# Probabilities transposed by VectorE and moved by DMA, context product in plain fp32

### What is the reference?

```python
# x 1x128x256, ctx 1x2048x128, H = 16 heads, D = 128
q = (layernorm(x) @ Wq).reshape(B, Sq, H, D)
k = (ctx @ Wk).reshape(B, Skv, H, D)
v = (ctx @ Wv).reshape(B, Skv, H, D)
q, k = rmsnorm(q, gq), rmsnorm(k, gk)
attn = softmax(einsum('bqhd,bkhd->bhqk', q, k) * scale)
x = x + einsum('bhqk,bkhd->bqhd', attn, v).reshape(B, Sq, H * D) @ Wo
x = x + gated_layer(layernorm(x))
x = x + experts(layernorm(x))
```

### Which lines change?

TensorE's transposes of the probabilities and both halves are gone. VectorE transposes 32x32 blocks of a head's probabilities from one SBUF tensor to another, 512 keys at a time. When the fourth head of a group is through, SyncE moves the blocks to their partitions with DMAs from SBUF to SBUF: 64 in a group, each from 32 partitions to 32 partitions with runs of 512 bytes, 64 KB in all. TensorE then multiplies the context by them in plain fp32, one product for a tile. The norms' rows have three buffers for two, and their loads stand between the moves in SyncE's program. A group's context product starts two slots later than before, and for the last two groups ScalarE takes a fourth of VectorE's share of the key squares. GpSimd no longer splits the context into halves. The diff, cut:

```diff
     TOP_K = 4
+    RB = 3
     HI = DI // 2
-    PT = 3
+    QB = 32
+    NQ = 4
+    KQ = KT // NQ
     WS = 5
...
     S_AT = 2 * UNITS
-    C_AT = S_AT + UNITS + 2
+    C_LAG = 4
+    T_LAG = 6
+    C_AT = S_AT + UNITS + C_LAG
     SLOTS = C_AT + G * UNITS
...
-    ctx_hi = at("ctx_hi", [P, KT, C], 0, F32R)
-    ctx_lo = at("ctx_lo", [P, KT, C], 8, F32R)
+    ctx_sb = at("ctx_sb", [P, KT, C], 0)
...
     u_hi = at("u_hi", [C, H, T], 48, F32R)
     u_lo = at("u_lo", [C, H, T], 56, F32R)
-    prob = [at(f"prob{i}", [T, GH, NKEY], 64 + 32 * i) for i in range(2)]
-    rbc = [at(f"rbc{i}", [P, NKEY], 128 + 8 * i) for i in range(2)]
+    prob = [at(f"prob{i}", [T, NKEY], kb) for i, kb in enumerate((8, 152))]
+    turned_sb = at("turned_sb", [P, KT, P // QB, GH, QB], 64)
+    pT = at("pT", [P, KT, P // QB, GH, QB], 96)
+    rbc = [at(f"rbc{i}", [P, NKEY], 128 + 8 * i) for i in range(RB)]
     rk_rows = nc.dram_tensor("rk_rows", [H, NKEY], F32)
...
 
...
-            for g in range(G):
+            def norm_rows(g):
 
                 sp.wait_ge(rkT_ready, g + 1)
                 sp.dma_start(rk_rows[GH * g:GH * g + GH, :].rearrange("h (t p) -> (h t) p", p=P),
@@ -353,24 +350,54 @@
                     sp.dma_start(dt_sb[:, :], dt.rearrange("(a e) -> a e", a=1).to_broadcast([P, DI])).then_inc(ld_dt, 16)
                     for n in range(DI // P):
                         sp.dma_start(dt_c[:, n:n + 1], dt[P * n:P * n + P].rearrange("(p a) -> p a", a=1)).then_inc(ld_dt, 16)
-                if g == 0:
-                    sp.wait_ge(pre_v, CTX_V)
-                    sp.wait_ge(ctx_lo_done, 4)
-                sp.wait_ge(rows_out, 16 * (g + 1))
-                for j in range(GH):
-                    h = GH * g + j
-                    if h >= 2:
-                        sp.wait_ge(sr_done, NC * (h - 1))
-                    sp.dma_start(rbc[h % 2][:, :], rk_rows[h:h + 1, :].to_broadcast([P, NKEY])).then_inc(rbc_ld[h % 2], 16)
+
+            def norm_row(h):
+
+                if h % GH == 0:
+                    sp.wait_ge(rows_out, 16 * (h // GH + 1))
+                if h >= RB:
+                    sp.wait_ge(sr_done, NC * (h - RB + 1))
+                sp.dma_start(rbc[h % RB][:, :], rk_rows[h:h + 1, :].to_broadcast([P, NKEY])).then_inc(rbc_ld[h % RB], 16)
+
+            def probs_across(g, n):
+
+                sp.wait_ge(blocks_turned, NQ * (GH * g + GH - 1) + n + 1)
+                if g > 0:
+                    sp.wait_ge(c_done, KT * (g - 1) + KQ * (n + 1))
+                t0, t1 = KQ * n, KQ * n + KQ
+                for a in range(P // QB):
+                    for b in range(P // QB):
+                        src = turned_sb[QB * a:QB * a + QB, :, :, :, :].rearrange("k t b j q -> k t b (j q)")
+                        dst = pT[QB * b:QB * b + QB, :, :, :, :].rearrange("k t a j q -> k t a (j q)")
+                        sp.dma_start(dst[:, t0:t1, a, :], src[:, t0:t1, b, :]).then_inc(pT_ld[n], 16)
+
+            norm_rows(0)
+            for h in range(RB):
+                norm_row(h)
+            for g in range(G):
+                if g > 0:
+                    probs_across(g - 1, 0)
+                    probs_across(g - 1, 1)
+                norm_row(GH * g + RB)
+                if g > 0:
+                    probs_across(g - 1, 2)
+                    probs_across(g - 1, 3)
+                if g < G - 1:
+                    norm_rows(g + 1)
+                    for h in range(GH * (g + 1), GH * (g + 1) + RB):
+                        norm_row(h)
 
             sp.wait_ge(sr_done, H * NC)
             load_experts(sp, 0)
+            for n in range(NQ):
+                probs_across(G - 1, n)
             load_experts(sp, 1)
-            sp.wait_ge(t_done, 3 * KT)
+            for n in range(NQ):
+                sp.wait_ge(pT_ld[n], PT_INC * G)
             down_v = down_proj.rearrange("e i d -> (e i) d").rearrange("(c p) d -> p c d", p=P)
             for c0, c1 in ((0, EC // 2), (EC // 2, EC)):
                 sp.dma_start(dww[:, c0:c1, :], down_v[:, c0:c1, :]).then_inc(ld_dw, 16)
-            sp.wait_ge(t_done, G * KT + 1)
+            sp.wait_ge(c_done, G * KT)
             load_experts(sp, 2)
             sp.wait_ge(x3_ready, 1)
             sp.dma_start(out[0, :, :], x3[:, :]).then_inc(stored, 16)
...
@@ -588,41 +607,19 @@
                 three_passes(s_bank[n % 3][:, :], u_hi[:, h, :], u_lo[:, h, :],
                              ctxT_hi[:, c0], ctxT_lo[:, c0]).then_inc(s_done, 1)
 
-            def turn_probs(m):
+            def times_ctx(m):
                 g, kt = m // KT, m % KT
                 if m == 0:
                     pe.wait_ge(pre_a, by(RW0, "a"))
-                    pe.wait_ge(rkT_ready, 2)
-                if kt == 0 and g < G - 1:
-                    pe.wait_ge(p_ready, GH * (g + 1))
-                if g == G - 1 and kt % (KT // EXP_PARTS) == 0:
-                    pe.wait_ge(p_ready, H + kt // (KT // EXP_PARTS))
-                if m >= 2:
-                    pe.wait_ge(lo_done, m - 1)
-                for j in range(GH):
-                    last = nc.tensor.transpose(t_home(m, j), prob[g % 2][:, j, kt * P:kt * P + P], ident[:, :])
-                    if j == GH - 1 or m == G * KT - 1 and j == GH // 2 - 1:
-                        last.then_inc(t_done, 1)
-
-            def times_ctx(m):
-                g, kt = m // KT, m % KT
-                if kt == 0 and 0 < g < G - 1:
-                    pe.wait_ge(oT_ready, g)
+                    pe.wait_ge(pre_v, by(RW0, "v"))
+                if kt == 0 and g == 2:
+                    pe.wait_ge(oT_ready, 1)
                 if kt == 0 and g == G - 1:
                     pe.wait_ge(sr_done, H * NC)
-                if m == 0:
-                    pe.wait_ge(ctx_lo_done, 4)
-
-                parts = ((0, HALF), (HALF, 2 * HALF)) if m == G * KT - 1 else ((0, 2 * HALF),)
-                for n, (c0, c1) in enumerate(parts):
-                    pe.wait_ge(lo_done, m + n + 1)
-                    pe.wait_ge(hi_done, m + n + 1)
-                    hi, lo, dst = pT_hi[:, m % PT, c0:c1], pT_lo[:, m % PT, c0:c1], c_bank(g)[:, c0:c1]
-                    nc.tensor.matmul(dst, ctx_hi[:, kt, :], hi, start=(kt == 0), stop=False)
-                    nc.tensor.matmul(dst, ctx_lo[:, kt, :], hi, start=False, stop=False)
-                    last = nc.tensor.matmul(dst, ctx_hi[:, kt, :], lo, start=False,
-                                            stop=(kt == KT - 1 and n == len(parts) - 1))
-                last.then_inc(c_done, 1)
+                if kt % KQ == 0:
+                    pe.wait_ge(pT_ld[kt // KQ], PT_INC * (g + 1))
+                nc.tensor.matmul(c_bank(g)[:, :], ctx_sb[:, kt, :], pT[:, kt, :, :, :].rearrange("p a j q -> p (a j q)"),
+                                 start=(kt == 0), stop=(kt == KT - 1)).then_inc(c_done, 1)
...
                 act.wait_ge(nmax_ready, h + 1)
-                row = prob[(h // GH) % 2][:, h % GH, :]
+                row = prob[h % 2][:, :]
                 nc.scalar.activation(row, row, ACT.Exp, bias=nmax[:, h:h + 1],
...
                     if 0 <= cu < G * UNITS:
                         m = 2 * cu + half
-                        act.wait_ge(t_done, m + 1)
-                        if m >= PT:
-                            act.wait_ge(c_done, m - PT + 1)
-                        if m < G * KT - 1:
-                            nc.scalar.activation(pT_hi[:, m % PT, :], t_bank[m % 2][:, :], ACT.Copy).then_inc(hi_done, 1)
-                        else:
-                            nc.scalar.activation(pT_hi[:, m % PT, 0:HALF], t_bank[m % 2][:, 0:HALF],
-                                                 ACT.Copy).then_inc(hi_done, 1)
-                            act.wait_ge(t_done, m + 2)
-                            nc.scalar.activation(pT_hi[:, m % PT, HALF:], bank[3][:, 0:HALF], ACT.Copy).then_inc(hi_done, 1)
                         if m % KT == 1 and m > KT:
                             leave_ctx(m // KT - 1)
-                    if half == 1 and su > 0 and su % 2 == 0 and su < G * UNITS:
+                    if half == 0 and su > 0 and su % 2 == 0 and su < G * UNITS:
                         exp_head(su // 2 - 1)
...
@@ -1103,20 +1092,29 @@
 
                 h, c = u // 2, 2 * (u % 2) + c2
                 n = NC * h + c
-                g, j = h // GH, h % GH
                 dve.wait_ge(s_done, n + 1)
-                dve.wait_ge(rbc_ld[h % 2], 16 * (h // 2 + 1))
-                if j == 0 and g >= 2:
-                    dve.wait_ge(t_done, KT * (g - 2) + (c + 1) * BANK // P)
+                dve.wait_ge(rbc_ld[h % RB], 16 * (h // RB + 1))
+                if h >= 2:
+                    dve.wait_ge(blocks_turned, NQ * (h - 2) + c + 1)
                 c0 = slice(c * BANK, c * BANK + BANK)
-                nc.vector.tensor_tensor_reduce(out=prob[g % 2][:, j, c0], in0=s_bank[n % 3][:, :],
```

(98 more changed lines are left out.)

### What did one profiled run look like?

The page is one execution under the profiler, slowest core; times in us unless marked ns, Lnnn a source line. Parts: engine busy times, 40 slices in busy tenths (PEclk is TensorE's granted clock), DMA queues, the critical chain, the costliest instruction groups (busy, mean ns, idle before and its releaser), DMA issues.

```text
span 254.8 us, 4109 instructions
## 1 busy us (share of the span) xinstructions
PE 247.0 (97%) x1271; PEld 200.7 (79%) x1271; DVE 178.6 (70%) x485; ACT 162.6 (64%) x497; POOL 37.1 (15%) x109
## 2 busy tenths in 40 slices
PE   6999999999999999999999999999999989999995
PEld 5765768788888888888888888888888655988884
DVE  0875785798887876886866978667558686676631
ACT  3676987677788666556663585657547835876522
POOL 3630274233025000215000000000000100000000
PEclk9999999999999999999999999999999999999999
DMA  6999300844443403413455134059996800000000
GB/s 191 400 378 349 112 0 6 332 166 165 170 168 165 166 15 157 165 40 126 168 150 225 21 147 166 3 156 379 375 350 179 293 3 0 0 0 3 3 0 21
DMA packets 21349, 37.64 MB, mean 148 GB/s; under 512 B 2368, under 2 KB 17744, under 8 KB 18896
## 3 DMA queue, kind: packets, MB, share of 16 engines
q1 hardware_dynamic: 21184, 37.13, 40.6%
q10 hardware_dynamic: 144, 0.26, 0.3%
HBM read 37.12 MB, written 0.26 MB: 147 GB/s over the span
## 4 chain that ended last, share of the span: by engine, by line
PE 87%; POOL 4%; DVE 3%; DMA 2%; issue 2%; ACT 1%; SPq 0%; DVEq 0%; POOLq 0%; ACTq 0%
PE bank L603 11%; PE bank L498 11%; PE bank L500 11%; PE bank L499 11%; PE bank L623 6%; PE bank L621 6%; PE bank L622 6%; PE bank L780 5%; PE bank L540 3%; PE bank L751 3%; PE bank L752 3%; PE bank L753 3%; PE bank L662 2%; DMA ctx_sb<-in_ctx 2%; PE bank L650 1%
## 5 line engine op out<-in xcount | busy, mean ns | idle before, releaser
L901 ACT ACTIVATE pT_hi<-bank 128x512 fp32r<-128x512 f32 x63 | 37.2, 596 | 38.6 <-PE bank L603 38.5
L1156 DVE TENSOR_TENSOR pT_lo<-bank,pT_hi 128x512 fp32r<-128x512 f32 x63 | 43.4, 690 | 24.0 <-ACT pT_hi L901 23.2
L1112 DVE CUSTOM_DVE_ANT_0 prob<-bank,rbc 128x512 f32<-128x512 f32 x64 | 43.2, 685 | 1.6
L920 ACT ACTIVATE bank<-bank 128x128 f32<-128x128 f32 x128 | 34.2, 268 | 13.6 <-PE bank L500 13.2
L603 PE MATMUL bank<-ident,prob 128*128 128x128 f32 x256 | 38.3, 272 | 0.0
L603 PEld LDWEIGHTS bank<-ident,prob 128*128 128x128 f32 x256 | 31.5, 140 | 8.2 <-DVE pT_lo L1156 0.5
L1095 DVE BATCH_NORM_STATS2 bn<-bank 128x6 f32<-128x128 f32 x128 | 28.4, 284 | 11.6 <-PE bank L500 11.6
L621 PE MATMUL bank<-pT_hi,ctx_hi 128*128 128x512 f32 (+1 forms) x65 | 30.5, 470 | 0.0
L853 ACT ACTIVATE prob<-prob,nmax 128x2048 f32<-128x2048 f32 x15 | 30.0, 1999 | 0.0
L498 PE MATMUL bank<-wk_hi,ctxT_hi 128*128 128x512 f32 x64 | 28.0, 438 | 0.0
L498 PE MATMUL bank<-ctxT_hi,u_hi 128*128 128x512 f32 x64 | 25.6, 399 | 0.0
(11 more groups left out here) (171 smaller groups left out, 437.2 us busy)
## 6 DMA issues: line engine op xcount, KB each, us to landing
rbc<-rk_rows SPq DMA_DIRECT2D x16, 1024.0 KB, 4.4
dww<-in_L_ffn_down_proj SPq DMA_DIRECT2D x2, 1792.0 KB, 13.6
guw<-in_L_ffn_gate_proj SPq DMA_DIRECT2D x4, 672.0 KB, 5.7
guw<-in_L_ffn_up_proj SPq DMA_DIRECT2D x4, 672.0 KB, 7.0
wq_sb<-in_L_xattn_Wq SPq DMA_DIRECT2D x1, 2048.0 KB, 10.4
wo<-in_L_xattn_Wo SPq DMA_DIRECT2D x1, 2048.0 KB, 18.8
ctx_sb<-in_ctx SPq DMA_DIRECT2D x4, 256.0 KB, 5.0
wv<-in_L_xattn_Wv SPq DMA_DIRECT2D x1, 1024.0 KB, 13.3
```

The lines of the kernel that those rows point to most:

```text
L901: nc.scalar.activation(pT_hi[:, m % PT, :], t_bank[m % 2][:, :], ACT.Copy).then_inc(hi_done, 1)
L920: last = nc.scalar.activation(kj, kj, ACT.Square, accum_out=ssq[:, g, j, t:t + 1])
L1112: nc.vector.tensor_tensor_reduce(out=prob[g % 2][:, j, c0], in0=s_bank[n % 3][:, :], in1=rbc[h % 2][:, c0], scale=1.0, scalar=-3.0e38, op0 ...
L1156: nc.vector.tensor_tensor(out=pT_lo[:, m % PT, :], in0=t_bank[m % 2][:, :], in1=pT_hi[:, m % PT, :].bitcast(F32), op=ALU.subtract).then_in ...
```

### How fast was the old version?

| | |
|---|---|
| median of 3 runs | 256.58 us (255.75 to 257.36) |
| the profiled execution: time, span | 256.55 us, 254.8 us |
| busy: PE, PEld, DVE, ACT, POOL | 247.0, 200.7, 178.6, 162.6, 37.1 us |
| granted TensorE clock | 1.000 |
| PE busy, 103 to 167 us / 167 to 195 us | 64.00 / 28.00 us |
| DVE busy, the same stretches | 48.95 / 18.93 us |
| q1, the queue of SyncE and its share of the 16 DMA engines | 37.13 MB, 40.6% |
| a 1,024 KB row of norms, issue to landing | 4.4 us |
| the norms' write to HBM (32 KB) | 1.8 us |

### What happened to the run time?

New time over old: 1.444, so slower.

The changed kernel takes 370.19 us (369.62 to 372.06, 4 runs) and the kernel before, on the same chips, 256.74 us (255.75 to 257.36, 4 runs): 1.444 times as long, 95% interval 1.439 to 1.449.

A forecast was written before the change was run, and what follows sets the result against it. The prediction took SyncE's unhidden transfer issues to set a group cycle of about 43 us, where TensorE needs 25. Context ending near 245 us plus an unchanged 60 us was given as about 303 us, range 267 to 332.

The forecast's parts named there:

- What bounded the kernel before: Attention stage: TensorE never idle between 103 and 195 us; transpose groups start 1.83 us apart with scores, 1.13 us without.
- The computing part: TensorE's context product: fp32 at 0.86 us replaces 1.13 us per key tile, saving 0.27 us on 64 tiles, 17 us.
- The block transpose: VectorE: it replaces the subtraction at about 0.69 us, so a later group's slot stays near 3.1 us.
- The forecast's case for the other side: Transfers issue in under 0.15 us, side by side; context ends near 183 us, kernel 243 us; faster by over 1%: 0.06.
- The cost of an issue: SyncE's queue: 64 transfers per group, one after another, at 0.4 us each, 26 us per group, not hidden.
- the forecast's own terms: Whole kernel: context ends near 245 us instead of 195, the remaining 60 us unchanged, about 303 us.
- The cycle of the groups: Groups 1 and 2: 26 us issues, some 3 us landing and norm row, 4.75 slots of 3.1 us; about 43 us.
- the last group's transfers: After the last scores, near 210 us: 64 transfers stand bare for 26 us, behind expert loads.
- The last four products: End of the context on TensorE: four products after the last landing stand bare, 3.4 us.

### Why the forecast had the direction right and the size wrong

The forecast was 303 us, 267 to 332; 370.2 us were measured, for 256.7 before.

**The main cause.** The probabilities' blocks cross the partitions in 256 transfers, and the one queue that issues them spends 0.65 us on each, with 16 KB in it as with 64 KB. That is 42.7 us for a group of four heads, in which TensorE has 25 us of work (16 tiles at 1.56 us), and it isn't hidden: VectorE has one tensor for the blocks and waits until they have landed, 100.1 us in all. With the transfers left out and two tensors for the blocks the kernel took 243.7 us for 370.2, 126.5 us less; with a quarter of the bytes in each transfer 364.2 us; with half of them issued by ScalarE's queue 303.3 us. So what costs is the number of issues on one queue, and not the bytes, the runs of 512 bytes or the DMA engines, which were half busy.

The Trainium skill, "DMA: Bandwidth & Descriptors", section "Issuing engines are not separate DMA queues", says that issuing from several engines saves only the time to initiate a DMA, "which is usually small relative to the DMA itself". The first half agrees with the runs: with both queues the core's 16 DMA engines were up to 0.91 busy, and a transfer landed 4.0 us after its issue for 2.0. The "usually" isn't this case: at 64 KB the issues were the limit, and the second queue saved 67 us. One issue, 0.60 us, is less than the 2.0 us to its landing, but landings overlapped (64 in 42.7 us) and issues on one queue didn't.

**What bounded the kernel before**: TensorE, 1.83 us for a tile with a score chunk. Right: with the transfers away TensorE was busy for all of 133 to 183 us, at 1.56 us for the same, and the kernel was 13 us faster than before.

**The computing part**: an fp32 product at 0.86 us for transposes and three passes at 1.13 us, 17 us saved in 64 tiles. Right in its parts: the fp32 product alone on the kernel before made it 11 us slower (267.3 us), as 64 times 0.17 us says. Of the 17 us the kernel without transfers kept 13; its context product also starts two slots later, and no run says where the other 4 us went. The block transpose was put at 0.69 us and took 0.70 us. The forecast's case for the other side, transfers that hide wholly, had the context end at 183 us and the kernel at 243; with the transfers left out it was 183 and 243.7 us.

**The cost of an issue**: this is the step that failed. It was taken as 0.4 us, between two rows of loads from HBM, 0.32 and 0.45 us. It was 0.65 us, so a group took 42.7 us and not 26. Four times the missing 16.7 us are 67 us, and 303 + 67 = 370 us, the measured time. That it meets to the microsecond is luck: the forecast's own terms, 245 us for the context and 60 for the rest, add up to 305 and not 303, and 245 + 67 = 312 us for the context stand against 307.8 in the trace. By the same sum the upper end of 332 us allowed only 0.5 us for an issue.

The 0.32 us was the price of a load that finds the queue idle. The same load of a norm's row took 0.32 us there, 0.43 us directly behind another such load, and 0.59 us directly behind the transfers of blocks. The transfers of blocks took 0.60 us even as the first behind an idle queue (at 142.98 and 202.19 us). Why they do, and hold up what follows them, no run shows. The trace of the kernel before had such issues too, loads of the experts' weights one behind the other:

```profile
168.01 0.55 SPq L306 DMA_DIRECT2D guw<-in_L_ffn_up_proj  x1
168.60 0.55 SPq L305 DMA_DIRECT2D guw<-in_L_ffn_gate_proj  x1
```

They start 0.59 us apart. With that for an issue the forecast's sum would have come to about 352 us, an estimate: 64 times 0.59 us is 38 us for a group, 12 more than 26, four times.

**The cycle of the groups**: issues, landing, and then 4.75 slots of two key tiles until the next group's blocks are there, 43 us. The form was right. The trace has 65, 59 and 56 us between the groups' first issues; less the 42.7 us of issues, 22, 16 and 13 us remain for the forecast's 17: right in the sum, 51 us, and not one by one. That nothing hides the last group's transfers was right too, 42.7 us; from the last context product on, nothing changed: 60 us before and after.

**The granted clock** was left out. It fell from 1.000 to 0.842 in the mean, to between 0.69 and 0.80 while a group was moved, and to 0.50 right behind a wait, where TensorE ran its passes at 0.43 us for 0.23. The last four products took 5.4 us and not 3.4. It fell only in the kernels in which TensorE waited; with the transfers away it was 1.000 again. Its share of the time wasn't measured by itself.

**Not tried**: a second tensor for the blocks while the transfers stay. That the single one keeps the next group back is read from VectorE's 100.1 us of waiting.

### What carries over to other kernels?

Price a transfer by its issue as well as its bytes: count the transfers on one queue, multiply by a measured issue of the same kind that stands directly behind another, and compare with the work that must hide them. A lone load's issue is too cheap a price for a stream of them (0.32 us against 0.59 for the same load here). If no row of that kind exists, let the range span the doubt. When a queue is the limit, fewer transfers or a second queue help, but keep the handovers as fine as before: four times larger ones, sent once for a group, won only 21 us of 370, and in their trace nothing overlapped the moves any more. Taking work off the bound engine is worth little (13 us here) if the data then goes a way that costs more than it saved.

### What did the runs show of the hardware?

An issue from SBUF to SBUF took about 0.60 us with 0.04 us to the next, for 16 KB and 64 KB, and 0.63 and 0.73 us for the first two of 256 KB. A load of a norm's row, 1,024 KB, took 0.32 us behind an idle queue, 0.43 us behind another such load and 0.59 us behind those transfers. Two queues issued side by side at 0.61 and 0.63 us each. With runs of 512 bytes from SBUF to SBUF the DMA engines were 0.84 to 0.91 busy at 179 to 209 GB/s. A block transpose in 32x32 blocks of 128x512 fp32 took 0.70 us on VectorE. The Trainium skill, "VectorE: DVE Perf Modes", section "The three transpose paths", says that this transpose gives a grid of separately turned blocks, "Useful for some layouts, useless for others." This case agrees: with the blocks left where the transpose put them the output isn't the reference's, and moving them across the partitions, with its waits, cost 126.5 us.
